# Transposes as plain matmuls with f32 results, and rounding corrected by several comparisons

## The chip, the cores and the metric

The kernel runs on the 8 cores of one Trainium2 chip (two dies of four cores). Every core runs the same program on its own data: four sequences, two cores to a sequence, each core owning half of its tokens. The time is the device time of the slowest core, in microseconds (us).

## The reference

A transformer layer with x of shape (4, 2048, 2048), 16 heads of width 128 and a hidden width of 5632:

```python
def _quant_input(x):
    s = 127.0 / jnp.clip(jnp.max(jnp.abs(x), axis=-1, keepdims=True), 1e-05, None)
    return jnp.clip(jnp.round(x * s), -128.0, 127.0) / s

# attention: q, k, v = layernorm(x) @ Wq, Wk, Wv
scores = jnp.einsum('bthd,bshd->bhts', q, k) * tril_mask
attn = softmax(scores / T ** 0.5)
x = x + (attn @ v) @ Wo

# feed-forward
xq = _quant_input(layernorm(x))
x1, x3 = split(xq @ w13.T)
inner = rmsnorm(square(relu(x1)) * x3) * norm_w
x = x + _quant_input(inner) @ w2.T
```

Both calls of `_quant_input` round an activation to integers, and these two roundings are what the change touches, beside every transpose.

## The kernel before

Each core keeps D = 2048 features and T = 2048 tokens of its sequence, of which the first TQ = 1024 are its own (NBQ = 8 tiles of 128 tokens). The stages follow one another, and each engine takes its instructions strictly in program order, with counting semaphores between engines.

1. Layernorm statistics and the normalised `lnx` (lines 133 to 225).
2. Attention, head by head (L261 to L431). Per head: projections q, k, v on TensorE (L280), copied out by ScalarE (L290); v is transposed in two rounds of 8 blocks of 128x128 (L308) into one PSUM bank of bf16 each, which VectorE copies to `vt` (L313, 128x1024); then for the query tiles j = 0 to 7 the scores (L334), two masks by VectorE (L345), the exponential by ScalarE (L355) and row sums (L371, L378); a reciprocal (L390), its broadcast (L396, L402), the product with `vt` (L421) and its scaling (L431). VectorE's masks of j = 0 stand right behind the two `vt` copies in its queue.
3. Output projection with Wo and the residual (L484, L497).
4. First quantisation (L531 to L618), for each of the 8 token tiles: two sums over the row on ScalarE (L542, L544), short statistics on VectorE, the normalised row `lntmp` (L565), its largest value (L570), the scaled value plus 0.5 `u1` (L584), a cast to int32 (L587) and back (L589) on ScalarE, then a comparison (L593) and a subtraction (L595) on VectorE, 16 transposes in two rounds (L611) and two copies into `xqfm` (L618). ScalarE's L542 of the next tile waits for L595 of this one.
5. First feed-forward product, gating and squares (L678 to L717).
6. Second quantisation (L776 to L814), for each of 16 halves of 128x2816 (8 tiles of two halves): scaled value plus 0.5 `u2` (L776, VectorE), cast to int32 (L780) and back to `fr2` (L782) on ScalarE, comparison (L788) and subtraction (L790) on VectorE, 22 transposes in rounds of 8, 8 and 6 (L805), three copies back into `arena` (L814). The third round reuses the bank of the first and waits for its copy. L776 of the next half stands behind the three copies in VectorE's queue.
7. Second feed-forward product and the residual (L868 to L890). The loads of `w2sl` wait until all of stage 6 is finished; those of `w13sl` wait in the same way for stage 4.

The identity `idp` is the moving operand of each transpose and the data is the stationary one, `t.transpose(out, data, idp)`.

Of the kernel before, what the change touches and what calls it, by code (L numbers as in the profile page):

```python
# [8 lines left out]
F32 = mybir.dt.float32  # L9
# [23 lines left out]
def build_program(T, D, H, F):  # L33
# [46 lines left out]
    rmsacc = sb0("rmsacc", [128, 16 * NBQ], F32)  # L80
    mxacc = sb0("mxacc", [128, 16 * NBQ], F32)
    PS = es0.enter_context(nc.psum_tensor("PS", [128, 4096], F32))
    PSb = PS[:].bitcast(BF16)

    (R_M, R_IS, R_NMIS, R_MX1, R_S1, R_RS1, R_SQRS1, R_RS,
     R_MX2, R_S2, R_RS2, R_RSS2, R_VAR, R_TMP, R_NRS1, R_NRS2) = range(16)
# [28 lines left out]
    def _(_sy):  # L115
# [135 lines left out]
        for h in range(H):  # L251
# [44 lines left out]

            for r in range(nrounds):
                n8 = min(8, NCS - r * 8)
                bco = (2 + (r % 2)) * 1024
                t.wait_ge(sS.h, ev_projevac)  # L300
                if r >= 2 and (h, r - 2) in ev_vt:
                    t.wait_ge(sV.h, ev_vt[(h, r - 2)])
                elif h >= 1 and (h - 1, r) in ev_vt:
                    t.wait_ge(sV.h, ev_vt[(h - 1, r)])
                ins = None
                for ii in range(n8):
                    i = r * 8 + ii
                    ins = t.transpose(PSb[:, bco + ii * 128: bco + ii * 128 + 128],  # L308
                                      vf[:, i * 128:(i + 1) * 128], idp[:])
                ins.then_inc(sT.h, 1)  # L310
                ev_trr = sT.inc()
                v.wait_ge(sT.h, ev_trr)
                v.tensor_copy(vt[:, r * 1024: r * 1024 + n8 * 128],  # L313
                              PSb[:, bco: bco + n8 * 128]).then_inc(sV.h, 1)
                ev_vt[(h, r)] = sV.inc()
            head_vt_done = sV.n

# [191 lines left out]
        wo_done_T = ev_womm[(NES - 1, NBQ - 1)]  # L509
        x1w_all = (dO[0].n, dO[1].n)  # L510

        esP5 = contextlib.ExitStack()
        x1t = esP5.enter_context(nc.sbuf_tensor("x1t", [128, 2 * D], F32))
        lntmp = esP5.enter_context(nc.sbuf_tensor("lntmp", [128, D], F32))
        u1 = esP5.enter_context(nc.sbuf_tensor("u1", [128, D], F32))
        xqt = esP5.enter_context(nc.sbuf_tensor("xqt", [128, D], BF16))
        it5 = esP5.enter_context(nc.sbuf_tensor("it5", [128, D], I32))

        ev_q1 = [0] * NBQ
        ev_ln2e = [0] * NBQ  # L520
# [3 lines left out]
        for tc in range(NBQ):  # L524
# [64 lines left out]
            s.copy(lntmp[:], it5[:]).then_inc(sS.h, 1)  # L589
            ev_kf = sS.inc()  # L590
            v.wait_ge(sS.h, ev_kf)
            cmp5 = it5[:].bitcast(F32)
            v.tensor_tensor(cmp5, lntmp[:], u1[:], op=ISGT)  # L593
            v.drain()
            v.tensor_tensor(xqt[:], cmp5, lntmp[:], op=SUB).then_inc(sV.h, 1)  # L595
            ev_q1[tc] = sV.inc()

            for r in range(nrt5):
                n8 = min(8, DC - r * 8)
                bco = (r % 2) * 1024  # L600
                t.wait_ge(sV.h, ev_q1[tc])
                if (tc, r - 2) in ev_xqe:
                    t.wait_ge(sV.h, ev_xqe[(tc, r - 2)])
                elif tc >= 1 and (tc - 1, r) in ev_xqe:
                    t.wait_ge(sV.h, ev_xqe[(tc - 1, r)])
                else:
                    t.wait_ge(sV.h, wo_done_v)
                ins = None
                for ii in range(n8):
                    c = r * 8 + ii  # L610
                    ins = t.transpose(PSb[:, bco + ii * 128: bco + ii * 128 + 128],  # L611
                                      xqt[:, c * 128:(c + 1) * 128], idp[:])
                ins.then_inc(sT.h, 1)
                ev_xqt = sT.inc()
                v.wait_ge(sT.h, ev_xqt)
                srcap = PSb[:, bco: bco + n8 * 128].rearrange("p (c w) -> p c w", w=128)
                dsta = xqfm[:].rearrange("p (c q) -> p c q", q=TQ)[:, r * 8: r * 8 + n8, tc * 128: tc * 128 + 128]
                v.tensor_copy(dsta, srcap).then_inc(sV.h, 1)  # L618
                ev_xqe[(tc, r)] = sV.inc()
# [2 lines left out]
        ph5_s = sS.n  # L622

        esP5.close()
        esX4.close()
        esR.close()
        esAR = contextlib.ExitStack()
        arena = esAR.enter_context(nc.sbuf_tensor("arena", [128, NBQ * F], BF16))
# [129 lines left out]
        u2 = esF65.enter_context(nc.sbuf_tensor("u2", [128, FH], F32))  # L758
        fr2 = esF65.enter_context(nc.sbuf_tensor("fr2", [128, FH], F32))
        it6 = esF65.enter_context(nc.sbuf_tensor("it6", [128, FH], I32))  # L760
        iqtm = esF65.enter_context(nc.sbuf_tensor("iqtm", [128, FH], BF16))
        ev_iqe = {}
        ev_iqt = {}
# [3 lines left out]
        for tc in range(NBQ):  # L767
            for fh in range(2):
                hf = tc * 2 + fh
                base6 = tc * F + fh * FH  # L770
                v.wait_ge(sV.h, ev_rows6[tc])
                if hf == 0:
                    v.wait_ge(sT.h, ffn1_T)
                    v.wait_ge(sS.h, ffn1_rms_last)
                v.drain()
                v.tensor_scalar(u2[:], arena[:, base6: base6 + FH], r2(tc, R_RSS2), 0.5,  # L776
                                op0=MUL, op1=ADD).then_inc(sV.h, 1)
                ev_u2v = sV.inc()
                s.wait_ge(sV.h, ev_u2v)
                s.copy(it6[:], u2[:])  # L780
                s.drain()
                s.copy(fr2[:], it6[:]).then_inc(sS.h, 1)  # L782
                ev_kf6 = sS.inc()
                v.wait_ge(sS.h, ev_kf6)
                if prev_hf is not None:
                    v.wait_ge(sT.h, ev_iqtr_last[prev_hf])
                cmp6 = it6[:].bitcast(F32)
                v.tensor_tensor(cmp6, fr2[:], u2[:], op=ISGT)  # L788
                v.drain()
                v.tensor_tensor(iqtm[:], cmp6, fr2[:], op=SUB).then_inc(sV.h, 1)  # L790
                ev_iqt[hf] = sV.inc()
                for r in range(nrt6):
                    n8 = min(8, HCH - r * 8)
                    bco = (r % 2) * 1024
                    t.wait_ge(sV.h, ev_iqt[hf])
                    if (hf, r - 2) in ev_iqe:
                        t.wait_ge(sV.h, ev_iqe[(hf, r - 2)])
                    elif prev_hf is not None and (prev_hf, r) in ev_iqe:
                        t.wait_ge(sV.h, ev_iqe[(prev_hf, r)])
                    else:  # L800
                        t.wait_ge(sV.h, ffn1_gated_last)
                    ins = None
                    for ii in range(n8):
                        c = r * 8 + ii
                        ins = t.transpose(PSb[:, bco + ii * 128: bco + ii * 128 + 128],  # L805
                                          iqtm[:, c * 128:(c + 1) * 128], idp[:])
                    ins.then_inc(sT.h, 1)
                    ev_tr = sT.inc()
                    ev_iqtr_last[hf] = ev_tr
                    v.wait_ge(sT.h, ev_tr)  # L810
                    srcap = PSb[:, bco: bco + n8 * 128].rearrange("p (c w) -> p c w", w=128)
                    dsta = arena[:, base6: base6 + FH].rearrange(
                        "p (c w) -> p c w", w=128)[:, r * 8: r * 8 + n8, :]
                    v.tensor_copy(dsta, srcap).then_inc(sV.h, 1)  # L814
                    ev_iqe[(hf, r)] = sV.inc()
                prev_hf = hf
# [158 lines left out]
```

## Time and profile before

| what | value |
|---|---|
| time, median of 2 runs | 3801.36 us (3728.02 to 3874.71) |
| profiled execution | 3750.94 us; span of its slowest core 3749.4 us |
| spans of the 8 cores | 3700.9 to 3749.4 us |
| TensorE busy | 2232.6 us (60% of the span) |
| VectorE busy | 901.0 us (24%) |
| ScalarE busy | 634.2 us (17%) |
| GpSimd busy | 113.1 us (3%) |
| chain that ended last | PE 47%, VectorE 19%, DMA 15%, ScalarE 10%, issue 5% |

The shares of busy time are averages over stages with very different limits, so the profile is best read stage by stage. "Granted clock" is the share of TensorE's full clock, 0.50 standing for 1.2 GHz and 1.00 for 2.4 GHz.

### The profile page before, as it was taken

The numbers are of one execution on the slowest core, as the hardware profiler recorded it, in microseconds if no ns is written. First come the engines' busy times: TensorE is split into PE (matmuls) and PEld (weight loads), VectorE is DVE, ScalarE is ACT, GpSimd is POOL, SyncE is SP. The second block draws the span as 40 slices with busy tenths as digits, with TensorE's granted clock in tenths as the row PEclk, the third lists the DMA queues.
The fourth block names the chain that finished last, engine by engine and source line by source line (L and its number), as shares of the span: only waits on it lengthen the run. The fifth ranks groups of instructions, "written<-read, shape, count | busy, mean of one in ns | idle before, by whom it ended". The sixth has DMA issues, their size and how long they took to land.

```text
span 3749.4 us, 35962 instructions; the slowest of 8 cores (3700.9 to 3749.4 us)
## 1 busy us (share of the span) xinstructions
PE 2232.6 (60%) x13868; PEld 1287.5 (34%) x14000; DVE 901.0 (24%) x1294; ACT 634.2 (17%) x1004; POOL 113.1 (3%) x111
## 2 busy tenths in 40 slices
PE   4107887778788777766003665555555660115998
PEld 1004444445444444422001222222222220114887
DVE  1651112221111222201352111111111115551000
ACT  0002222211111221100231111111111112220001
POOL 1000000000000000000000000000000000000000
PEclk7558888777888787889556877777778885556999
DMA  5531211111321111075214222222222200005864
GB/s 92 100 113 12 24 17 18 18 18 18 31 21 18 18 18 17 1 126 106 82 45 60 45 45 45 45 45 45 45 45 45 45 0 0 0 0 83 134 118 95
DMA packets 238903, 173.84 MB, mean 46 GB/s; under 512 B 104432, under 2 KB 219120, under 8 KB 237584
## 3 DMA queue, kind: packets, MB, share of 16 engines
q0 software_dynamic: 200720, 112.79, 23.2%
q1 hardware_dynamic: 38016, 58.74, 5.5%
q8 instruction: 115, 1.88, 0.2%
q14 instruction: 52, 0.43, 0.0%
HBM read 267.39 MB, written 16.78 MB: 76 GB/s over the span
## 4 chain that ended last, share of the span: by engine, by line
PE 47%; DVE 19%; DMA 15%; ACT 10%; issue 5%; ACTq 1%; DVEq 1%; SPq 1%; POOL 0%; POOLq 0%
PE PS L678 17%; PE PS L280 15%; DMA xrl<-x1sp 6%; DMA xts<-xtm 4%; PE PS L421 4%; DVE rzrow L390 3%; PE PS L371 3%; PE PS L334 2%; DMA xsl<-xfm 2%; ACT gt L698 2%; ACT Ebuf L355 2%; DVE mxacc L710 2%; DVE arena L707 2%; DVE gt L704 2%; PE PS L396 2%
## 5 line engine op out<-in xcount | busy, mean ns | idle before, releaser
L678 PE MATMUL PS<-w13sl,xqfm 128*128 128x512 bf16 x2759 | 651.2, 398 | 434.2 <-ACT gt L717 402.5
L280 PE MATMUL PS<-lnx,wqkv_sb 128*128 128x512 bf16 x2496 | 556.4, 383 | 61.6 <-DVE lnx L220 33.5
L678 PEld LDWEIGHTS PS<-w13sl,xqfm 128*128 128x128 bf16 x2816 | 284.0, 101 | 801.1 <-issue 499.3
L280 PEld LDWEIGHTS PS<-lnx,wqkv_sb 128*128 128x128 bf16 x2560 | 251.0, 98 | 363.3 <-issue 77.8
L868 PE MATMUL PS<-w2sl,arena 128*128 128x256 bf16 x2816 | 310.1, 274 | 31.0 <-DMA w2sl<-w2t 31.0
L868 PEld LDWEIGHTS PS<-w2sl,arena 128*128 128x128 bf16 x2816 | 276.4, 98 | 64.7 <-issue 31.3
L704 DVE TENSOR_TENSOR gt<-gt,PS 128x512 f32<-128x512 f32 x88 | 60.5, 688 | 906.6 <-ACT gt L698 906.6
L805 PE MATMUL PS<-idp,iqtm 128*128 128x128 bf16 x352 | 42.6, 308 | 271.7 <-DVE iqtm L790 270.2
L355 ACT ACTIVATE Ebuf<-PS 128x512 bf16<-128x512 f32 (+1 forms) x320 | 172.7, 554 | 154.2 <-DVE PS L345 97.6
L693 ACT ACTIVATE rsb<-PS,rows 128x512 bf16<-128x512 f32 x88 | 59.1, 672 | 694.9 <-PE PS L678 694.9
L334 PE MATMUL PS<-qf,kf 128*128 128x128 bf16 x1152 | 140.2, 275 | 51.9 <-ACT Ebuf L355 50.0
L313 DVE COPY vt<-PS 128x1024 bf16<-128x1024 bf16 x32 | 20.6, 686 | 593.0 <-PE PS L308 593.0
L484 PE MATMUL PS<-wosl,attnout 128*128 128x512 bf16 x501 | 121.4, 400 | 63.6 <-DVE stg L497 43.5
L371 PE MATMUL PS<-Ebuf,ones_c 128*1 128x128 bf16 x1152 | 120.8, 272 | 39.7 <-ACT Ebuf L355 30.6
L421 PE MATMUL PS<-Ebuf,vt 128*128 128x128 bf16 x1152 | 123.2, 253 | 27.5 <-DVE rzb L402 27.5
L611 PE MATMUL PS<-idp,xqt 128*128 128x128 bf16 x128 | 14.9, 308 | 205.0 <-DVE xqt L595 205.0
L805 PEld LDWEIGHTS PS<-idp,iqtm 128*128 128x128 bf16 x352 | 35.0, 141 | 279.5 <-issue 279.5
L396 PE MATMUL PS<-rzrow,ones1f 1*128 1x512 f32 x64 | 60.0, 1089 | 117.3 <-DVE rzrow L390 117.3
L290 ACT ACTIVATE qf<-PS 128x512 bf16<-128x512 f32 x32 | 19.1, 597 | 654.3 <-PE PS L280 654.3
L334 PEld LDWEIGHTS PS<-qf,kf 128*128 128x128 bf16 x1152 | 92.3, 120 | 95.4 <-issue 89.2
L421 PEld LDWEIGHTS PS<-Ebuf,vt 128*128 128x128 bf16 x1152 | 94.7, 116 | 52.2 <-issue 52.2
L371 PEld LDWEIGHTS PS<-Ebuf,ones_c 128*1 128x1 bf16 x1152 | 90.4, 103 | 61.7 <-issue 59.7
(104 smaller groups left out, 1724.8 us busy)
## 6 DMA issues: line engine op xcount, KB each, us to landing
w13sl<-w13t POOLq DMA_DIRECT2D x22, 2048.0 KB, 14.9
wqkv_sb<-wqkv POOLq DMA_DIRECT2D x48, 512.0 KB, 11.8
w2sl<-w2t POOLq DMA_DIRECT2D x8, 2816.0 KB, 22.0
xsl<-xfm SPq DMA_DIRECT2D x64, 256.0 KB, 2.6
xbbf<-xfm POOLq DMA_DIRECT2D x16, 512.0 KB, 6.4
xts<-xtm SPq DMA_DIRECT2D x32, 256.0 KB, 4.2
wosl<-wo POOLq DMA_DIRECT2D x4, 2048.0 KB, 24.4
x1sp<-stg SPq DMA_DIRECT2D x32, 256.0 KB, 3.6
```

The source lines that it names most:

```text
L280: ins = t.matmul(PS[:, bank * 512: bank * 512 + 512], wqkv_sb[:, base + wofs + c * 128: base + wofs + c * 128 + 128], lnx[:, c * T + tsl * ...
L334: ins = t.matmul(PS[:, bank * 512 + (uu % 4) * 128: bank * 512 + (uu % 4) * 128 + 128], kf[:, i * 128:(i + 1) * 128], qf[:, j * 128:(j + 1 ...
L355: s.activation(Ebuf[:, epar + secoff(j) + u0 * 128: epar + secoff(j) + u0 * 128 + wsl * 128], PS[:, bank * 512: bank * 512 + wsl * 128], A ...
L371: ins = t.matmul(PS[0:1, 3072:3072 + 128], ones_c[:], Ebuf[:, epar + secoff(j) + uu * 128: epar + secoff(j) + uu * 128 + 128], start=(uu = ...
L390: v.reciprocal(rzrow[0:1, :], Zsb[0:1, :]).then_inc(sV.h, 1)
L396: ins = t.matmul(PS[:, 2048 + qs * 512: 2048 + qs * 512 + 512], ones1f[:], rzrow[0:1, qs * 512: qs * 512 + 512], start=True, stop=True)
L421: ins = t.matmul(PS[:, j * 512: j * 512 + 128], vt[:, i * 128:(i + 1) * 128], rhs, start=(i == 0), stop=(i == NCS - 1))
L484: ins = t.matmul(PS[:, tc * 512: tc * 512 + 512], attnout[:, c * TQ + tc * 128: c * TQ + tc * 128 + 128], wosl[:, (esl % 2) * DC * 512 + c ...
L678: ins = t.matmul(PS[:, (bank0 + tloc) * 512: (bank0 + tloc) * 512 + 512], xqfm[:, c * TQ + tc * 128: c * TQ + tc * 128 + 128], w13sl[:, sl ...
L704: v.tensor_tensor(gt2[:], gt1[:], PS[:, tloc * 512: tloc * 512 + 512], op=MUL).then_inc(sV.h, 1)
L805: ins = t.transpose(PSb[:, bco + ii * 128: bco + ii * 128 + 128], iqtm[:, c * 128:(c + 1) * 128], idp[:])
L868: ins = t.matmul(PS[:, tc * 512: tc * 512 + ES2W], arena[:, tc * F + c * 128: tc * F + c * 128 + 128], w2sl[:, (e2 % 2) * HC * ES2W + c * ...
```

## The change

Every transpose becomes a plain matmul with the same operands, whose result is f32 and so takes two PSUM banks for a round of 8 blocks instead of one; the three kinds of copies (L313, L618, L814) read f32 instead of bf16. In both quantisations the single comparison is replaced by several: the first compares the value with k+1, k and k-1 and sums the three results, the second compares with k, k+1, k+2, k-1 and k-2 and sums the five. Each operation is an instruction of its own on VectorE over the whole tile, followed by a drain, in new f32 buffers f5a to f5c (128x2048) and f6a to f6c (128x2816). The buffers of the output projection are released before those of the first quantisation are placed. The core of the diff:

```diff
-                bco = (2 + (r % 2)) * 1024
+                bco = (2 + 2 * (r % 2)) * 512
...
-                    ins = t.transpose(PSb[:, bco + ii * 128: bco + ii * 128 + 128],
-                                      vf[:, i * 128:(i + 1) * 128], idp[:])
+                    ins = t.matmul(PS[:, bco + ii * 128: bco + ii * 128 + 128],
+                                   vf[:, i * 128:(i + 1) * 128], idp[:],
+                                   start=True, stop=True)
...
                 v.tensor_copy(vt[:, r * 1024: r * 1024 + n8 * 128],
-                              PSb[:, bco: bco + n8 * 128]).then_inc(sV.h, 1)
+                              PS[:, bco: bco + n8 * 128]).then_inc(sV.h, 1)
...
+        esX4.close()
         esP5 = contextlib.ExitStack()
...
+        f5a = esP5.enter_context(nc.sbuf_tensor("f5a", [128, D], F32))
+        f5b = esP5.enter_context(nc.sbuf_tensor("f5b", [128, D], F32))
+        f5c = esP5.enter_context(nc.sbuf_tensor("f5c", [128, D], F32))
...
-            cmp5 = it5[:].bitcast(F32)
-            v.tensor_tensor(cmp5, lntmp[:], u1[:], op=ISGT)
-            v.drain()
-            v.tensor_tensor(xqt[:], cmp5, lntmp[:], op=SUB).then_inc(sV.h, 1)
+            v.tensor_scalar(f5b[:], lntmp[:], 1.0, None, op0=ADD)
+            v.drain()
+            v.tensor_tensor(f5c[:], f5b[:], u1[:], op=ISGT)
+            v.drain()
+            v.tensor_tensor(f5a[:], lntmp[:], u1[:], op=ISGT)
+            v.drain()
+            v.tensor_tensor(f5a[:], f5a[:], f5c[:], op=ADD)
+            v.drain()
+            v.tensor_scalar(f5b[:], f5b[:], -2.0, None, op0=ADD)
+            v.drain()
+            v.tensor_tensor(f5c[:], f5b[:], u1[:], op=ISGT)
+            v.drain()
+            v.tensor_tensor(f5a[:], f5a[:], f5c[:], op=ADD)
+            v.drain()
+            v.tensor_scalar(f5a[:], f5a[:], -1.0, None, op0=ADD)
+            v.drain()
+            v.tensor_tensor(xqt[:], f5a[:], lntmp[:], op=SUB).then_inc(sV.h, 1)
...
-                cmp6 = it6[:].bitcast(F32)
-                v.tensor_tensor(cmp6, fr2[:], u2[:], op=ISGT)
-                v.drain()
-                v.tensor_tensor(iqtm[:], cmp6, fr2[:], op=SUB).then_inc(sV.h, 1)
+                v.tensor_tensor(f6a[:], fr2[:], u2[:], op=ISGT)
+                v.drain()
+                v.tensor_scalar(f6b[:], fr2[:], 1.0, None, op0=ADD)
+                v.drain()
+                v.tensor_tensor(f6c[:], f6b[:], u2[:], op=ISGT)
+                v.drain()
+                v.tensor_tensor(f6a[:], f6a[:], f6c[:], op=ADD)
+                v.drain()
+                v.tensor_scalar(f6b[:], f6b[:], 1.0, None, op0=ADD)
+                v.drain()
+                v.tensor_tensor(f6c[:], f6b[:], u2[:], op=ISGT)
+                v.drain()
+                v.tensor_tensor(f6a[:], f6a[:], f6c[:], op=ADD)
+                v.drain()
+                v.tensor_scalar(f6b[:], f6b[:], -3.0, None, op0=ADD)
+                v.drain()
+                v.tensor_tensor(f6c[:], f6b[:], u2[:], op=ISGT)
+                v.drain()
+                v.tensor_tensor(f6a[:], f6a[:], f6c[:], op=ADD)
+                v.drain()
+                v.tensor_scalar(f6b[:], f6b[:], -1.0, None, op0=ADD)
+                v.drain()
+                v.tensor_tensor(f6c[:], f6b[:], u2[:], op=ISGT)
+                v.drain()
+                v.tensor_tensor(f6a[:], f6a[:], f6c[:], op=ADD)
+                v.drain()
+                v.tensor_scalar(f6a[:], f6a[:], -2.0, None, op0=ADD)
+                v.drain()
+                v.tensor_tensor(iqtm[:], f6a[:], fr2[:], op=SUB).then_inc(sV.h, 1)
```

The transposes and copies of both quantisations change like those of `vt`.

## Rows read from the trace of the kernel before

**Rows 1.** Busy time by stage: attention, quantisation 1, first product, quantisation 2.

```profile
core 4: us, PE busy (x) PEld busy (x) DVE busy (x) ACT busy (x) POOL busy (x), PEclk, DMA share, GB/s
282.00:1592.00 1310.00, 1028.04 (x7168) 610.15 (x7232) 268.69 (x464) 269.45 (x481) 48.08 (x42) 0.82 0.18 18
...
1818.00:1998.00 180.00, 14.92 (x128) 13.01 (x128) 100.05 (x144) 67.66 (x65) 0.65 (x2) 0.50 0.13 47
1998.00:3105.00 1107.00, 651.25 (x2759) 284.03 (x2816) 184.43 (x281) 180.57 (x354) 25.03 (x22) 0.79 0.28 43
3105.00:3397.00 292.00, 42.61 (x352) 35.00 (x352) 166.65 (x159) 82.96 (x38) 0.17 (x1) 0.50 0.00 0
```

**Rows 2.** Timeline of one half (start, length, engine, line, idle before) in quantisation 2.

```profile
3139.59 1.69 DVE L776 TENSOR_SCALAR u<-arena,rows 128x2816 f32<-128x2816 bf16 x1
3141.37 2.54 ACT L780 CAST it<-u 128x2816 int32<-128x2816 f32 x1 [12.26 <-DVE u L776]
...
3146.68 3.09 DVE L788 TENSOR_TENSOR it<-fr,u 128x2816 f32<-128x2816 f32 x1 [5.40 <-ACT fr L782]
...
3153.19 2.75 PE L805 MATMUL PS<-idp,iqtm 128*128 128x128 bf16 x22 [14.71 <-DVE iqtm L790]
3154.31 0.69 DVE L814 COPY arena<-PS 128x1024 bf16<-128x1024 bf16 x1 [1.37 <-PE PS L805]
...
3155.16 0.69 DVE L814 COPY arena<-PS 128x1024 bf16<-128x1024 bf16 x1 [0.16 <-PE PS L805]
3156.05 0.56 DVE L814 COPY arena<-PS 128x768 bf16<-128x768 bf16 x1 [0.20 <-PE PS L805]
3156.70 1.69 DVE L776 TENSOR_SCALAR u<-arena,rows 128x2816 f32<-128x2816 bf16 x1
```

**Rows 3.** Groups by line and form: busy us, mean ns, idle before.

```profile
L790 DVE TENSOR_TENSOR iqtm<-it,fr 128x2816 bf16<-128x2816 f32 x16 | 49.5, 3092 | 1.2
...
L776 DVE TENSOR_SCALAR u<-arena,rows 128x2816 f32<-128x2816 bf16 x16 | 27.0, 1686 | 1.6
...
L402 DVE COPY rzb<-PS 128x1024 f32<-128x1024 f32 x16 | 19.6, 1224 | 65.7 <-PE PS L396 65.7
...
L595 DVE TENSOR_TENSOR xqt<-it,lntmp 128x2048 bf16<-128x2048 f32 x8 | 18.3, 2292 | 0.6
...
L584 DVE TENSOR_SCALAR u<-lntmp,rows 128x2048 f32<-128x2048 f32 x8 | 10.3, 1286 | 0.8
...
L170 DVE TENSOR_SCALAR rows<-PS 1x2048 f32<-1x2048 f32 x1 | 2.3, 2278 | 3.7 <-PE PS L163 3.7
```

**Rows 4.** Timeline of quantisation 1: copies, and what follows them on VectorE.

```profile
1848.40 0.69 DVE L618 COPY xqfm<-PS 128x1024 bf16<-128x1024 bf16 x1 [1.37 <-PE PS L611]
...
1849.25 0.69 DVE L618 COPY xqfm<-PS 128x1024 bf16<-128x1024 bf16 x1 [0.16 <-PE PS L611]
...
1851.30 0.15 DVE L547 TENSOR_SCALAR rows<-rows 128x1 f32<-128x1 f32 x1 [1.35 <-ACT lntmp L544]
```

**Rows 5.** Timeline of one head, from the transposes of v to the first exponential.

```profile
1055.20 1.05 PE L308 MATMUL PS<-idp,vf 128*128 128x128 bf16 x16 [1.00 <-ACT vf L290]
1055.91 1.29 DVE L313 COPY vt<-PS 128x1024 bf16<-128x1024 bf16 x2 [37.28 <-PE PS L308]
...
1056.09 0.50 PE L334 MATMUL PS<-qf,kf 128*128 128x128 bf16 x6
1057.11 0.29 DVE L345 TENSOR_TENSOR PS<-PS,tri_sb 128x128 f32<-128x128 f32 x1
...
1057.75 0.99 ACT L355 ACTIVATE Ebuf<-PS 128x256 bf16<-128x256 f32 x2 [2.81 <-DVE PS L345]
```

**Rows 6.** Stretches: a short head, a long head, and the moment of the transposes.

```profile
366.83:445.56 78.73, 61.38 (x449) 36.14 (x453) 16.80 (x29) 16.74 (x30) 4.03 (x5) 0.87 0.21 21
854.37:939.11 84.74, 67.33 (x448) 40.58 (x452) 16.80 (x29) 16.84 (x30) 3.43 (x4) 0.77 0.21 19
...
1055.10:1059.50 4.40, 2.47 (x34) 1.94 (x34) 2.77 (x9) 0.98 (x2) 0.00 (x0) 1.00 0.02 6
```

**Rows 7.** Timeline, the first product after quantisation 2.

```profile
3426.52 3.79 PE L868 MATMUL PS<-w2sl,arena 128*128 128x256 bf16 x17 [31.03 <-DMA w2sl<-w2t]
```

More of the change, by code:

```diff
@@ L82, in build_program @@
     PS = es0.enter_context(nc.psum_tensor("PS", [128, 4096], F32))
-    PSb = PS[:].bitcast(BF16)
     (R_M, R_IS, R_NMIS, R_MX1, R_S1, R_RS1, R_SQRS1, R_RS,
@@ L610, in _ @@
                     c = r * 8 + ii
-                    ins = t.transpose(PSb[:, bco + ii * 128: bco + ii * 128 + 128],
-                                      xqt[:, c * 128:(c + 1) * 128], idp[:])
+                    ins = t.matmul(PS[:, bco + ii * 128: bco + ii * 128 + 128],
+                                   xqt[:, c * 128:(c + 1) * 128], idp[:],
+                                   start=True, stop=True)
                 ins.then_inc(sT.h, 1)
@@ L615, in _ @@
                 v.wait_ge(sT.h, ev_xqt)
-                srcap = PSb[:, bco: bco + n8 * 128].rearrange("p (c w) -> p c w", w=128)
+                srcap = PS[:, bco: bco + n8 * 128].rearrange("p (c w) -> p c w", w=128)
                 dsta = xqfm[:].rearrange("p (c q) -> p c q", q=TQ)[:, r * 8: r * 8 + n8, tc * 128: tc * 128 + 128]
@@ L624, in _ @@
         esP5.close()
-        esX4.close()
         esR.close()
@@ L760, in _ @@
         it6 = esF65.enter_context(nc.sbuf_tensor("it6", [128, FH], I32))
+        f6a = esF65.enter_context(nc.sbuf_tensor("f6a", [128, FH], F32))
+        f6b = esF65.enter_context(nc.sbuf_tensor("f6b", [128, FH], F32))
+        f6c = esF65.enter_context(nc.sbuf_tensor("f6c", [128, FH], F32))
         iqtm = esF65.enter_context(nc.sbuf_tensor("iqtm", [128, FH], BF16))
@@ L804, in _ @@
                         c = r * 8 + ii
-                        ins = t.transpose(PSb[:, bco + ii * 128: bco + ii * 128 + 128],
-                                          iqtm[:, c * 128:(c + 1) * 128], idp[:])
+                        ins = t.matmul(PS[:, bco + ii * 128: bco + ii * 128 + 128],
+                                       iqtm[:, c * 128:(c + 1) * 128], idp[:],
+                                       start=True, stop=True)
                     ins.then_inc(sT.h, 1)
@@ L810, in _ @@
                     v.wait_ge(sT.h, ev_tr)
-                    srcap = PSb[:, bco: bco + n8 * 128].rearrange("p (c w) -> p c w", w=128)
+                    srcap = PS[:, bco: bco + n8 * 128].rearrange("p (c w) -> p c w", w=128)
                     dsta = arena[:, base6: base6 + FH].rearrange(
```

## The prediction

> **What bounds the kernel now.** I read the busy time by stage first, because the shares of the page average over stages with different limits. In attention and the first product TensorE leads; in the two quantisations it is nearly idle, at a granted clock of 0.50 (1.2 GHz), and VectorE and ScalarE share the time [rows 1]. Quantisation 1 takes 180 us and quantisation 2 takes 292 us. The question for each is whether its VectorE work lies beside something or on the path. The timeline of one half answers it [rows 2]: L776 runs, then ScalarE casts, and VectorE sits idle for 5.40 us until the second cast is done; L788 and L790 follow; only then do TensorE's 22 transposes start, having been idle for 14.71 us; the three copies drain them, and 0.09 us after the last copy's end (3156.61) L776 of the next half begins. The period is 3156.70 - 3139.59 = 17.11 us, and nothing in it runs beside anything of another half but a fraction of TensorE's rounds. So whatever is added to VectorE there lengthens the kernel one for one. The same holds for quantisation 1 between the second cast and L595, since the next tile's L542 waits for L595; after L595, VectorE's two copies lie beside ScalarE's two sums [rows 4]. The stage behind quantisation 2 gives no cover either: its weights are asked for only when the stage is done, and TensorE was idle for 31.03 us before L868 [rows 7].
>
> **The change, part by part.** Prices first. A two-tensor instruction on f32 costs 3.092 us over 2816 columns and 2.292 us over 2048, and the gap to it behind a drain is 1.2/16 = 0.6/8 = 0.075 us [rows 3]. For comparison the operation does not matter: L788 (a comparison) takes 3.09 us and L790 (a subtraction) 3.092 us [rows 2, 3]. An instruction with one tensor and f32 result costs 1.686 us over 2816 and 1.286 us over 2048 [rows 3]. The added ones read f32 from SBUF; the 2048 row does so too, and the 2816 row follows it in proportion although it reads bf16, so I take both. They also differ in having an immediate constant only and, some of them, in writing in place; the upper bound for that is one column at a time, 2.278 us for 2048 (L170, which reads PSUM) and 3.092 for 2816.
>
> 1. Quantisation 2, each of 16 halves. Before: 2 two-tensor instructions. After: 5 comparisons, 4 additions and 1 subtraction, so 10 two-tensor ones, and 5 with one tensor. Added: 8 x 3.092 = 24.74, 5 x 1.686 = 8.43, 13 gaps x 0.075 = 0.98, together 34.14 us. Times 16: 546.3 us, all on the path as shown.
>
> 2. Quantisation 1, each of 8 tiles. Before 2 two-tensor instructions; after 6, and 3 with one tensor. Added: 4 x 2.292 = 9.17, 3 x 1.286 = 3.86, 7 x 0.075 = 0.53, together 13.55 us. Times 8: 108.4 us, on the path.
>
> 3. The copies. An f32 copy of 128x1024 out of PSUM costs 1.224 us [rows 3] where the bf16 one costs 0.69 us [rows 2, 4]. For 768 columns the slope between 1024 and 2048 ((2.278 - 1.224)/1024 = 1.03 ns a column) gives 0.96 us. In quantisation 2 the first copy starts at 3154.31 and the third ends at 3156.61, 2.30 us; with f32 they stand back to back, 2 x 1.224 + 0.96 + 2 x 0.07 = 3.55 us. The third round of transposes waits for the first copy; before, the third copy could start 1.05 us behind the first one's end (3155.00 to 3156.05), and now that is 3154.31 + 1.22 + 1.05 = 3156.58, ahead of the second copy's end at 3156.83, so it adds nothing. Added: 1.25 x 16 = 20.0 us. In quantisation 1 the copies would end at 1848.40 + 2 x 1.224 + 0.07 = 1850.92, while L547 behind them waits until 1851.30 for ScalarE [rows 4]: hidden by 0.4 us, except in the last tile, which has no next one: +1 us. Without that cover it would be 8 us. In attention the two `vt` copies go from 1.29 to 2.5 us, and the masks of j = 0 are queued right behind them; TensorE has its scores ready at 1056.6, VectorE starts the masks at 1057.11 with no idle time, and ScalarE waits for them [rows 5]. The rest of the head hangs on these exponentials, so each head gets 2 x (1.224 - 0.69) = 1.07 us longer: 17 us over 16 heads. If the head absorbs it later, it is 0.
>
> 4. The matmuls in place of transposes. They stream the same 128 columns of the identity: in attention 16 transposes took 1.05 us and six plain matmuls right behind them 0.50 us, of which the larger part is the last one's own length [rows 5]. I take no difference. The upper bound is that each takes twice its step, which at the low clock adds some 0.86 us to a round of 8 (22 took 2.75 us, of which the start of the third round waits), 2.6 us a half, 41 us in quantisation 2 and about 14 us in attention. Below nothing is possible too, by the clock; that is a rival below.
>
> The Trainium skill (Perfetto Trace Analysis, "Transposes") advises the transpose and not a standard matmul, since it skips the arithmetic. It states no price, and by it alone the sum could only grow; the rows show none for the step from one column block to the next.
>
> 5. Releasing the buffers of the output projection earlier and the wider PSUM rounds cost nothing: no wait is added, and the loads into the new places already wait for the end of that stage.
>
> Sum: 546.3 + 108.4 + 20.0 + 1 + 17 = 692.7 us. The profiled execution took 3750.94 us, so 4443.6 us. It lies 1.3% under the median of the two runs (3801.36), which differ by 147 us between themselves; from the median the same sum gives 4494, and from the lower run 4421.
>
> **The rivals.**
>
> The clock rises. In attention the granted clock differs between heads: 0.87 in one of 78.73 us, 0.77 in one of 84.74 us, with the same work [rows 6]; the mean is 1310/16 = 81.9 us [rows 1]. If plain matmuls kept the clock up where transposes did not, every head could be like the short one: -3.1 x 16 = -50 us. In quantisation 2 the first copy would start as soon behind the first transpose as in attention (1055.91 - 1055.20 = 0.71 us at clock 1.00 [rows 5, 6], against 3154.31 - 3153.19 = 1.12 us): -7 us for 16 halves. Total 4387 us. For it: the clock was at 0.50 throughout both quantisations. Against it: TensorE works there for 2.75 of 17.11 us, and will for 2.75 of some 52 us, and in attention the transposes are 1.05 us of 82, and the clock stood at 1.00 while they ran. Chance 10%.
> The Trainium skill (TensorE: Matmul & The Clock Gate, "Part 4: PE-mode transpose") states this rule, that transposes do not count as activity for the clock. By that rule and these rows the gain is at most the one worked out; no stretch of this trace is long enough in transposes to prove it.
>
> The one-tensor instructions run at one column a cycle, for the immediate or for writing in place: 24 x (2.278 - 1.286) + 80 x (3.092 - 1.686) = 24 + 112 = 136 us more, 4580 us. Against it: L584 reads and writes f32 in SBUF at the higher rate. Chance 8%.
>
> Not slower: the added VectorE work is hidden. Place: the two quantisations; mechanism: VectorE's new instructions fall into time in which it idles. In a half it idles for 5.40 + 1.37 + 0.16 + 0.20 = 7.13 us; all of that filled 16 times would give back 114 us and leave 4330 us, still far slower. It would come within 2% only if some 618 of the 693 us were hidden, which needs quantisation to run beside the matmuls of the first product; then 3790 us. The order of each engine's queue forbids it: the scales need the maxima of the whole product. Chance 1%.
>
> **How the numbers follow.** Forecast as worked out (spread of the starting run and of the small terms: 4410 to 4500) 80%; clock 10%; slow one-tensor instructions 8%; hidden 1%; the rest 1%. Predicted 4444 us. The range reaches to the clock's case below and to the slow instructions above, 4385 to 4580. All cases but the hidden one are slower by over 2%, which is about what a measurement of this kernel can tell from no change: slower 0.985, same 0.01, faster 0.005.
>
> **What would show it.** In the profile after: ten two-tensor instructions of 3.09 us and five of 1.69 us in each half, a period of about 52.5 us (17.1 + 34.1 + 1.25), quantisation 2 lasting some 858 us and quantisation 1 some 289 us; copies of 1.22 and 0.96 us; heads about 1.1 us longer, with the `vt` copies back to back and no idle time before the masks; the first and second product unchanged; VectorE's busy time near 901 + 655 + 16 x 1.5 + 8 x 1.1 + 16 x 1.1 = 1605 us. One-tensor instructions at 2.3 and 3.1 us would show the second rival, a granted clock above 0.50 in the quantisations or heads under 80 us the first. The prediction is wrong if VectorE overlaps instructions that I take as serial, or if the long pauses of TensorE change the clock of the products behind them.

## The result and the profile after

| | before | changed |
|---|---|---|
| median of all runs | 3751.59 us (10 runs) | 4420.92 us (11 runs) |
| lowest to highest | 3728.02 to 3874.71 us | 4413.84 to 4620.68 us |
| profiled execution | 3750.94 us | 4420.6 us, span 4419.1 us |

The ratio of the changed kernel to the one before is 1.1825, with a 95% interval of 1.1788 to 1.1861. In some executions of any version one die is granted a lower clock and takes some per cent longer; ratios here leave those out. The forecast was 4444 us in a range of 4385 to 4580, and started from the profiled execution of before, 3750.94 us.

The page's first part, of the changed kernel:

```profile
span 4419.1 us, 36490 instructions; the slowest of 8 cores (4379.4 to 4419.1 us)
## 1 busy us (share of the span) xinstructions
PE 2241.2 (51%) x13868; PEld 1300.6 (29%) x14000; DVE 1575.1 (36%) x1558; ACT 634.4 (14%) x1004; POOL 113.1 (3%) x111
```

TensorE and ScalarE do the same work as before; VectorE's busy time rose from 901.0 to 1575.1 us, by 674 us, and the time of the profiled execution by 670 us. The busy time by stretch shows where, quantisation 1 first and then quantisation 2 (the columns are those of [rows 1]):

```profile
1831.47:2118.86 287.39, 14.92 (x128) 13.02 (x128) 210.71 (x200) 67.66 (x65) 0.56 (x1) 0.50 0.08 29
3240.40:4072.66 832.26, 42.58 (x352) 34.96 (x352) 703.59 (x304) 81.19 (x32) 0.00 (x0) 0.50 0.00 0
```

TensorE's and ScalarE's busy times in both are those of [rows 1] to within 2 us, and the granted clock is 0.50 as it was. Cut at the same events in both traces, the stages compare as follows (attention from the first L280, which is L279 after, to the load of Wo; quantisation 1 from the first load of `x1t` to the load of `w13sl`; quantisation 2 from the first L776, which is L796 after, to the load of `w2sl`):

| stage | before | after | difference | forecast | difference, mean of the 8 cores |
|---|---|---|---|---|---|
| up to attention | 282.5 | 285.6 | +3.1 | 0 | +4.6 |
| attention | 1310.3 | 1335.8 | +25.5 | +17 | +12.4 |
| output projection | 226.8 | 210.1 | -16.7 | 0 | -4.5 |
| quantisation 1 | 178.3 | 287.4 | +109.1 | +109.4 | +108.7 |
| first product | 1124.3 | 1121.5 | -2.8 | 0 | -2.5 |
| quantisation 2 | 274.6 | 832.3 | +557.7 | +566.3 | +557.6 |
| second product | 352.6 | 346.4 | -6.2 | 0 | -2.3 |

Before, after and their difference are those of the slowest core, which is core 4 in both profiles. The last column shows what of them belongs to that core alone: the quantisations grew alike on all eight cores, while attention grew by 12.4 us on average and the output projection hardly changed.

A half of quantisation 2 in the timeline, from the last comparison on, answers to [rows 2]:

```profile
4004.37 3.09 DVE L829 TENSOR_TENSOR f6c<-f6b,u 128x2816 f32<-128x2816 f32 x1
4007.54 3.09 DVE L831 TENSOR_TENSOR f6a<-f6a,f6c 128x2816 f32<-128x2816 f32 x1
4010.71 1.63 DVE L833 TENSOR_SCALAR f6a<-f6a 128x2816 f32<-128x2816 f32 x1
4012.41 3.09 DVE L835 TENSOR_TENSOR iqtm<-f6a,fr 128x2816 bf16<-128x2816 f32 x1
...
4015.75 1.86 PE L850 MATMUL PS<-idp,iqtm 128*128 128x128 bf16 x16 [48.59 <-DVE iqtm L835]
4016.87 3.23 DVE L860 CAST arena<-PS 128x1024 bf16<-128x1024 f32 x3 [1.37 <-PE PS L850]
...
4018.24 0.80 PE L850 MATMUL PS<-idp,iqtm 128*128 128x128 bf16 x6 [0.62 <-DVE arena L860]
4020.19 1.69 DVE L796 TENSOR_SCALAR u<-arena,rows 128x2816 f32<-128x2816 bf16 x1
```

VectorE's instructions stand one behind another, TensorE has been idle for 48.59 us (14.71 before), and the third round of matmuls starts behind the first copy and is done before the second copy ends. The first and the last start of the line that opens a half give the period, before and after:

```profile
L776 DVE TENSOR_SCALAR u<-arena,rows x16: 1685/1686/1687, 3122.2 to 3379.1; 128x2816 f32<-128x2816 bf16 x16
L796 DVE TENSOR_SCALAR u<-arena,rows x16: 1685/1686/1687, 3240.4 to 4020.2; 128x2816 f32<-128x2816 bf16 x16
```

(4020.2 - 3240.4)/15 = 51.99 us, against (3379.1 - 3122.2)/15 = 17.13 us for L776 before: 34.86 us more in each half.

The groups by line and form have the prices (mean ns of one behind the busy time), with the changed kernel's instructions beside those of [rows 3]:

```profile
L807 DVE TENSOR_TENSOR f6a<-fr,u 128x2816 f32<-128x2816 f32 x16 | 49.5, 3093 | 86.7 <-ACT fr L802 86.7
...
L313 DVE CAST vt<-PS 128x1024 bf16<-128x1024 f32 x32 | 37.7, 1219 | 587.7 <-PE PS L307 587.7
...
L809 DVE TENSOR_SCALAR f6b<-fr 128x2816 f32<-128x2816 f32 x16 | 26.0, 1627 | 1.2
...
L612 DVE TENSOR_TENSOR xqt<-f5a,lntmp 128x2048 bf16<-128x2048 f32 x8 | 18.3, 2292 | 0.6
...
L860 DVE CAST arena<-PS 128x768 bf16<-128x768 f32 x16 | 15.3, 956 | 0.0
...
L604 DVE TENSOR_SCALAR f5b<-f5b 128x2048 f32<-128x2048 f32 x8 | 9.8, 1227 | 0.6
```

### The profile page after: what moved, and what is told of

Same layout as the page of the kernel before. It is cut to its first block, busy times and chain, and to the rows that moved or that the text cites. A ratio compares the mean times of both kernels' runs of the same rounds, so it can differ in the third digit from the quotient of the medians.

```text
span 4419.1 us, 36490 instructions; the slowest of 8 cores (4379.4 to 4419.1 us)
## 1 busy us (share of the span) xinstructions
PE 2241.2 (51%) x13868; PEld 1300.6 (29%) x14000; DVE 1575.1 (36%) x1558; ACT 634.4 (14%) x1004; POOL 113.1 (3%) x111
## 4 chain that ended last, share of the span: by engine, by line
PE 39%; DVE 32%; DMA 13%; ACT 8%; issue 5%; DVEq 1%; ACTq 1%; SPq 1%; POOL 0%; POOLq 0%
PE PS L695 15%; PE PS L279 12%; DMA xrl<-x1sp 5%; PE PS L421 3%; DMA xts<-xtm 3%; DVE rzrow L390 2%; PE PS L371 2%; PE PS L334 2%; DMA xsl<-xfm 2%; ACT gt L715 1%; ACT Ebuf L355 1%; DVE mxacc L727 1%; DVE arena L724 1%; DVE gt L721 1%; PE PS L396 1%
## 5 line engine op out<-in xcount | busy, mean ns | idle before, releaser
L279 PE MATMUL PS<-lnx,wqkv_sb 128*128 128x512 bf16 x2496 | 551.4, 380 | 62.6 <-DVE lnx L219 34.6
L279 PEld LDWEIGHTS PS<-lnx,wqkv_sb 128*128 128x128 bf16 x2560 | 249.9, 98 | 360.4 <-issue 63.4
L313 DVE CAST vt<-PS 128x1024 bf16<-128x1024 f32 x32 | 37.7, 1219 | 587.7 <-PE PS L307 587.7
L628 PE MATMUL PS<-idp,xqt 128*128 128x128 bf16 x128 | 14.9, 309 | 310.1 <-DVE xqt L612 310.1
L800 ACT CAST it<-u 128x2816 int32<-128x2816 f32 x16 | 40.6, 2537 | 706.5 <-DVE u L796 706.5
L936 DVE TENSOR_TENSOR ost<-ost,xrl 128x256 f32<-128x256 f32 x64 | 27.2, 425 | 317.6 <-DMA xrl<-x1sp 279.8
## 6 DMA issues: line engine op xcount, KB each, us to landing
w13sl<-w13t POOLq DMA_DIRECT2D x22, 2048.0 KB, 14.9
```

Source lines behind the costliest of these rows:

```text
L279: ins = t.matmul(PS[:, bank * 512: bank * 512 + 512], wqkv_sb[:, base + wofs + c * 128: base + wofs + c * 128 + 128], lnx[:, c * T + tsl * ...
```

## The experiments

Theory 1 says that every added VectorE instruction of the quantisations is on the path, and the f32 copies where nothing covers them. The rivals say that part of it is hidden, or that the plain matmuls act by themselves, through the clock (theory 2) or through their own length (theory 3). Stages are cut as in the table above and averaged over the 8 cores of the profiled execution. Ratios are to the kernel before, run on the same chip, which took about 3738 us.

### The comparisons alone

The comparisons of the changed kernel, with the transposes and copies of before:

```diff
-                    ins = t.matmul(PS[:, bco + ii * 128: bco + ii * 128 + 128],
-                                   vf[:, i * 128:(i + 1) * 128], idp[:],
-                                   start=True, stop=True)
+                    ins = t.transpose(PSb[:, bco + ii * 128: bco + ii * 128 + 128],
+                                      vf[:, i * 128:(i + 1) * 128], idp[:])
```

(and the same for `xqt` and `iqtm`)

> The comparisons as in the changed kernel, all transposes and copies as in the kernel before. Theory 1 (every added VectorE instruction lies on the path): 16 halves x (8 x 3.092 + 5 x 1.627 + 13 x 0.075 = 33.85 us) + 8 tiles x 13.5 us = 542 + 108 = 650 us over the kernel before, ratio 1.173. Rival: part of it is hidden, and the rest of the 670 us between the profiles comes from the transposes; then under 600 us.

Measured: ratio 1.1725 (1.1687 to 1.1764), 645 us on 3738. This is the forecast of theory 1 and excludes that a noticeable part is hidden: of some 682 us by the ratio (0.1825 x 3738), 645 belong to the comparisons. The stages say it more sharply. Quantisation 1 grew by 107.5 us and quantisation 2 by 542.6 us, where 108 and 542 were expected, and attention did not grow (1308.8 us after 1309.3).

### The transposes alone

The other half of the change: the comparison as before in both quantisations, everything else changed. Against the changed kernel:

```diff
-                v.tensor_tensor(f6a[:], fr2[:], u2[:], op=ISGT)
-                v.drain()
-                v.tensor_scalar(f6b[:], fr2[:], 1.0, None, op0=ADD)
...
-                v.tensor_tensor(iqtm[:], f6a[:], fr2[:], op=SUB).then_inc(sV.h, 1)
+                cmp6 = it6[:].bitcast(F32)
+                v.tensor_tensor(cmp6, fr2[:], u2[:], op=ISGT)
+                v.drain()
+                v.tensor_tensor(iqtm[:], cmp6, fr2[:], op=SUB).then_inc(sV.h, 1)
```

> The changed transposes and f32 copies everywhere, the comparisons as in the kernel before. Theory 1 (only the copies on the path cost): 16 heads x 1.07 us + 16 halves x 0.93 us (three copies took 3.23 us together in the profile after, against 2.30 us) + 1 us = 33 us over the kernel before, some 0.9%. Theory 2 (plain matmuls also raise the granted clock): 50 us less than that, so 17 us under the kernel before. Theory 3 (a plain matmul takes twice the step of a transpose): 88 us over it.

Measured: 3758.16 and 3759.78 us, some 20 us above the kernel before; two values are too few for an interval. That is 13 us under theory 1, 37 us above theory 2 and 68 us under theory 3. The stages show where theory 1 is right and where it is not. Quantisation 2 grew by 14.9 us, which is the growth of its three copies (16 x 0.93 us) and nothing else. Quantisation 1 grew by 0.8 us, so its copies are hidden but for the last tile, as the forecast had it. Attention grew by 10.6 us instead of 17. The next experiments look at attention.

### Only the transposes of v

```diff
-                bco = (2 + (r % 2)) * 1024
+                bco = (2 + 2 * (r % 2)) * 512
-                    ins = t.transpose(PSb[:, bco + ii * 128: bco + ii * 128 + 128],
-                                      vf[:, i * 128:(i + 1) * 128], idp[:])
+                    ins = t.matmul(PS[:, bco + ii * 128: bco + ii * 128 + 128],
+                                   vf[:, i * 128:(i + 1) * 128], idp[:],
+                                   start=True, stop=True)
-                              PSb[:, bco: bco + n8 * 128]).then_inc(sV.h, 1)
+                              PS[:, bco: bco + n8 * 128]).then_inc(sV.h, 1)
```

> Only the transposes of v are plain matmuls with f32 copies; all else as before. Theory 1: each head 1.07 us longer, 17 us in all, the attention stage 1327 us instead of 1310. Theory 2: heads near 79 us, attention 1275 us or less. Rival 4: the 25.5 us by which the attention stage grew between the two profiles is all caused by the change, and it appears here too, with attention at 1336 us.

Measured: ratio 1.0044 (1.0015 to 1.0072), 16 us, with an interval of 6 to 27 us. The attention stage took 1324.1 us on average, 14.8 us more than before, and 1331.6 us on its longest core. So theory 1 holds about in size, a clock that keeps heads near 79 us does not, and the rival by which the whole 25.5 us come from the change (1336 us) does not either. The timeline of one head of the changed kernel shows the mechanism, against [rows 5]:

```profile
1066.23 2.36 DVE L313 CAST vt<-PS 128x1024 bf16<-128x1024 f32 x2 [36.56 <-PE PS L307]
...
1066.41 0.50 PE L334 MATMUL PS<-qf,kf 128*128 128x128 bf16 x6
1068.51 0.29 DVE L345 TENSOR_TENSOR PS<-PS,tri_sb 128x128 f32<-128x128 f32 x1
...
1069.14 0.99 ACT L355 ACTIVATE Ebuf<-PS 128x256 bf16<-128x256 f32 x2 [3.88 <-DVE PS L345]
```

The masks start 2.28 us behind the first copy's start, where it was 1.20 us. Averaged over the heads and the 8 cores, from the starts of L431 and L345 in each trace, the way from a head's evacuation (its last VectorE instruction, L431) to the masks of the next head is 39.09 us before and 39.01 us with the comparisons alone; with f32 copies it is 40.08 us in the changed kernel, in the one with only its transposes, and in this one. That is 0.99 us more than in the kernel before and 1.07 us more than with the comparisons alone, where 1.07 was forecast. From the masks to the reciprocal (L390) it is 20.96 us before and 20.77, 20.70 and 20.96 us in those three: no loss, and in two of them a small gain. A whole head grew by 0.78, 0.64 and 0.84 us, and the attention stage by 12.4, 10.6 and 14.8 us. The 25.5 us of the table above are partly those of one core: the profiled core is the one of the eight with the longest heads (83.47 us; the other seven 82.15 to 82.55).

### v projected first

The v projection comes before q and k, and the transposes and copies stand between the projections of q and k, where VectorE has nothing to do:

```diff
-            for wofs, width, dst in ((0, TQ, qf), (D, T, kf), (2 * D, T, vf)):
+            for wofs, width, dst in ((2 * D, T, vf), (0, TQ, qf), (D, T, kf)):
+                if dst is qf:
+                    ev_vevac = sS.n
+                if dst is kf:
+                    for r in range(nrounds):
...
+                        t.wait_ge(sS.h, ev_vevac)
...
-            for r in range(nrounds):
...
+            t.wait_ge(sS.h, ev_projevac)
```

> The kernel before, with the projection of v made first and its transposes and copies placed between the projections of q and k, so that VectorE copies vt while TensorE works on k. Theory 1 (the copies delay the masks of j = 0): the masks start some 1.2 us earlier in every head, 16 x 1.2 = 19 us less than the kernel before. If the copies were not on the path: no change (0 us).

> The same new place of the v transposes, but as plain matmuls with f32 copies. Theory 1: the copies are hidden in either form, so the time equals that of the bf16 version with v first (0 us between them, 19 us less than the kernel before). Theory 2 or 3 (the matmuls act through the clock or through their own length): a difference to that version remains, 15 us or more either way.

Measured: ratio 0.991 (0.9881 to 0.9939) with bf16 transposes and 0.9906 (0.9878 to 0.9934) with plain matmuls and f32 copies. Two things follow. Here TensorE's part still stands in a dense stretch of TensorE work while the copies are hidden, and matmuls with f32 copies cost what transposes with bf16 copies cost; so in the old place the price of that part lay in the copies. And the gain, 34 us, is nearly double of what was expected. Attention of one core, before, with v first in bf16, and with v first in f32 (busy time by stretch, core 1 of each):

```profile
277.00:1581.00 1304.00, 1028.72 (x7232) 609.70 (x7230) 268.13 (x464) 269.70 (x481) 48.07 (x42) 0.82 0.18 18
```

```profile
287.00:1549.00 1262.00, 991.57 (x7232) 579.73 (x7230) 269.49 (x464) 268.82 (x481) 48.09 (x42) 0.87 0.18 18
```

```profile
285.00:1552.00 1267.00, 996.23 (x7232) 583.01 (x7230) 286.21 (x463) 268.89 (x481) 48.09 (x42) 0.87 0.18 18
```

The same 7232 matmuls keep TensorE busy for 37 and 32 us less, at a granted clock of 0.87 instead of 0.82. Averaged over heads and cores (v first in bf16), the way from evacuation to masks fell from 39.09 to 38.34 us, 12 us over 16 heads. That is less than the copies' 1.3 us: the first scores of a head start when they did, 38.0 us behind the evacuation, since the transposes still stand in front of them among the projections, and the masks now start 0.38 us behind those scores instead of 1.05. The way from masks to reciprocal fell from 20.96 to 19.57 us: 22 us which no copy explains. Over that stretch the granted clock is 0.66 on average before and 0.80 with v first. The rest of the head became 0.34 us shorter, so that the attention stage fell by 40.0 us (1309.3 to 1269.3) on average, while the ratio, which goes by the slowest core, gives 34.

### A pause in front of the masks

To tell whether the early start itself keeps the clock up, one or two copies of 1.22 us were put between the first scores and their masks in the f32 version with v first:

```diff
+                    if j == 0:
+                        v.wait_ge(sT.h, ev_Sb[(h, j, bch)])
+                        v.tensor_copy(rzb[:], PS[:, 1024:2048])
```

> The f32 version with v projected first, and one more VectorE copy of 128x1024 f32 (1.22 us, result overwritten later) between the scores of j = 0 and their masks, in every head. Theory P (the start of the masks counts one for one and nothing else): from evacuation to masks 38.34 -> 39.6 us a head, from masks to reciprocal unchanged at 19.5 us, the kernel 1.22 x 16 = 20 us slower than without the pause, ratio 0.996 to the kernel before. Theory C (the early scores gained a further 1.4 us a head because the granted clock was still high, and a pause loses it): from masks to reciprocal back to 20.9 us, the kernel 42 us slower, ratio 1.002.

> The same with two such copies (2.5 us), so that the masks start later behind the scores than in the changed kernel. Theory P: from evacuation to masks 40.9 us, from masks to reciprocal 19.5 us, the kernel 40 us slower than without the pause, ratio 1.001. Theory C: from masks to reciprocal 20.9 us or more, the kernel 62 us slower, ratio 1.007. If the clock mattered only up to a first threshold, both pauses give the same length from masks to reciprocal.

With one copy there is no ratio, and mainly the trace, of an execution of 3760.25 us, is used; with two copies the ratio is 1.0016 (0.9985 to 1.0048), which holds theory P's 1.001 and not theory C's 1.007. The stretches inside a head do not follow theory P, though. From masks to reciprocal it took 20.91 us with one copy, which is theory C's number, but 19.98 us with two, where theory C expected 20.9 or more and theory P 19.5. The averages over heads and cores, in the order of how late the masks of j = 0 start behind the head's first scores:

| version | masks behind first scores, us | granted clock, masks to reciprocal | masks to reciprocal, us |
|---|---|---|---|
| v first, bf16 | 0.38 | 0.80 | 19.57 |
| v first, f32 | 0.38 | 0.80 | 19.42 |
| before | 1.05 | 0.66 | 20.96 |
| v first, f32, one pause | 1.52 | 0.65 | 20.91 |
| changed kernel | 2.12 | 0.65 | 20.77 |
| v first, f32, two pauses | 2.82 | 0.73 | 19.98 |

TensorE's scores show it in the groups by line and form (mean ns of one): without a pause (core 1), with one copy and with two (core 4).

```profile
L339 PE MATMUL PS<-qf,kf 128*128 128x128 bf16 x1152 | 125.9, 249 | 75.6 <-ACT Ebuf L360 57.9 <-ACT kf L314 15.9
```

```profile
L339 PE MATMUL PS<-qf,kf 128*128 128x128 bf16 x1152 | 140.9, 276 | 68.9 <-ACT Ebuf L363 50.8 <-ACT kf L314 15.9
```

```profile
L339 PE MATMUL PS<-qf,kf 128*128 128x128 bf16 x1152 | 137.1, 272 | 69.8 <-ACT Ebuf L365 51.6 <-ACT kf L314 15.9
```

Theory P (the start of the masks counts and nothing else) falls: one pause of 1.22 us made the heads 3.2 us longer, 82.05 us against 78.85 us (each the average of six cores, without the two that had the longest heads). Theory C is right that a pause goes with a lower clock, but not that a longer one loses more: the second copy, which put the masks another 1.3 us behind the scores, left the heads as long as they were (81.97 us on average of six cores). The stretch is shorter where its clock is higher, to within 0.2 us. What decides that clock stays open. These runs show only that its level moves with the start of the masks, and not in one direction.

### Fusing the constant into the comparison

```diff
-            v.tensor_scalar(f5b[:], lntmp[:], 1.0, None, op0=ADD)
-            v.drain()
-            v.tensor_tensor(f5c[:], f5b[:], u1[:], op=ISGT)
+            v.scalar_tensor_tensor(f5c[:], lntmp[:], 1.0, u1[:], op0=ADD, op1=ISGT)
```

(and so for every constant, in both quantisations)

> The changed kernel, but each constant is added inside the comparison by one instruction with two tensors and a constant, so that the 5 (3) one-tensor instructions of a half (tile) are gone and the result is the same. If the fused form costs what the two-tensor instruction costs (3.09 and 2.29 us): 16 x 5 x (1.627 + 0.075) + 8 x 3 x (1.25 + 0.075) = 136 + 32 = 168 us less than the changed kernel, so about 510 us over the kernel before, ratio 1.136. If the fused form is slower per column, the gain shrinks.

Measured: ratio 1.1386 (1.1298 to 1.1474), expected 1.136. The fused instruction has the price of the plain one, from the groups by line and form:

```profile
L803 DVE SCALAR_TENSOR_TENSOR f6c<-fr,u 128x2816 f32<-128x2816 f32 x16 | 49.5, 3092 | 1.2
```

So the one-tensor instructions were on the path one for one too: taking them away gave back 0.044 x 3738 = 164 us of the 168 expected. By stage it is 31.2 us in quantisation 1 and 136.6 us in quantisation 2, together 167.8 us.

### Rounding by addition of a constant

Adding 1.5 x 2^23 (MAGIC, 12582912) to an f32 value makes a sum so large that f32 has no bits left for a fraction, so that the addition itself rounds to an integer. Taking the sum from the constant gives that integer with its sign turned, which is what `iqtm` held before as well. What becomes of values halfway between two integers was not looked at. Two instructions stand in place of the scaled value, the casts, the comparison and the subtraction:

```diff
-                v.tensor_scalar(u2[:], arena[:, base6: base6 + FH], r2(tc, R_RSS2), 0.5,
-                                op0=MUL, op1=ADD).then_inc(sV.h, 1)
...
-                s.copy(it6[:], u2[:])
-                s.drain()
-                s.copy(fr2[:], it6[:]).then_inc(sS.h, 1)
...
-                v.tensor_tensor(cmp6, fr2[:], u2[:], op=ISGT)
-                v.drain()
-                v.tensor_tensor(iqtm[:], cmp6, fr2[:], op=SUB).then_inc(sV.h, 1)
+                v.tensor_scalar(u2[:], arena[:, base6: base6 + FH], r2(tc, R_RSS2), MAGIC,
+                                op0=MUL, op1=ADD)
+                v.drain()
+                v.tensor_scalar(iqtm[:], u2[:], -1.0, MAGIC, op0=MUL, op1=ADD).then_inc(sV.h, 1)
```

(and the same in quantisation 1)

> The kernel before, but rounding by adding and subtracting 1.5 x 2^23 in two one-tensor instructions on VectorE, with no casts on ScalarE and no comparison. A half: 17.1 us less two casts, comparison and subtraction (2.54 + 2.54 + 3.09 + 3.09 + gaps 0.5) plus one instruction of 1.63 + 0.07 us, so about 7.1 us; 16 x 10.1 = 161 us. A tile of quantisation 1: 8.8 - 1.4 = 7.4 us less, 8 x 7.4 = 59 us. Together 220 us less than the kernel before, ratio 0.941. If the quantisations were bound by something else than this chain, less.

> Both: rounding by addition of a constant and v projected first. If the two gains add: 220 + 19 = 239 us less than the kernel before, ratio 0.936.

Measured: ratio 0.9408 (0.937 to 0.9447) with the new rounding alone, and 0.9323 (0.9277 to 0.9369) together with v first, expected 0.941 and 0.936. A half in the timeline of the first of the two:

```profile
3103.60 1.69 DVE L768 TENSOR_SCALAR u<-arena,rows 128x2816 f32<-128x2816 bf16 x1
3105.43 1.63 DVE L773 TENSOR_SCALAR iqtm<-u 128x2816 bf16<-128x2816 f32 x1
...
3107.31 2.75 PE L788 MATMUL PS<-idp,iqtm 128*128 128x128 bf16 x22 [4.47 <-DVE iqtm L773]
3108.43 0.69 DVE L797 COPY arena<-PS 128x1024 bf16<-128x1024 bf16 x1 [1.37 <-PE PS L788]
...
3110.83 1.69 DVE L768 TENSOR_SCALAR u<-arena,rows 128x2816 f32<-128x2816 bf16 x1
```

The period is 7.23 us instead of 17.11. With the new rounding alone quantisation 1 fell by 58.6 us and quantisation 2 by 158.2 us, where 59 and 161 were expected. Both versions are faster than the kernel before; the second is the fastest that was run, and takes 253 us (0.0677 x 3738) off it. That is the 220 us expected of the rounding and the 34 us measured for v first; the 19 us expected for v first were too few here too.

## Why the prediction was right

**Every added VectorE instruction of the quantisations is on the path.** Right, shown by the comparisons alone (+645 us) and from the other side by the fused form and the new rounding, which gave back what they left out. The steps of the sum, against what was measured:

- Quantisation 2 was put at 566.3 us and measured at 557.7. Of the 0.5 us a half too much, 0.30 us come from the one-tensor instructions, taken at 1.686 us from L776 and measured at 1.627; L776 multiplies by a value from memory, which the new ones don't. Another 0.3 us come from the three copies: 3.23 us together instead of 3.55, since they overlap a little at their ends.
- Quantisation 1 was put at 109.4 us and measured at 109.1. The one-tensor instructions were 0.06 us cheaper here as well (1.227 us). The copies were hidden behind ScalarE's sums, as the 0.8 us of the transposes alone show.
- Attention was put at 17 us. The masks did start about 1.07 us later in each head (0.99 against the kernel before), but two of the three versions won 0.2 to 0.3 us back before the reciprocal, so that the stage grew by 10.6 to 14.8 us on average. The forecast took all of the delay as lasting. The profiled core grew by 25.5 us, for the reason given above.
- No difference between a plain matmul and a transpose: right. The groups of both kernels show the same mean in quantisation 2, before and after:

```profile
L805 PE MATMUL PS<-idp,iqtm 128*128 128x128 bf16 x352 | 42.6, 308 | 271.7 <-DVE iqtm L790 270.2
L850 PE MATMUL PS<-idp,iqtm 128*128 128x128 bf16 x352 | 42.6, 307 | 828.9 <-DVE iqtm L835 818.9
```

**What missed.** The sum made 692.7 us of what was 669.7 between the two profiled executions, some 674 on the average of their cores, and some 682 by the ratio. Some 9 us of the difference to the profiles lie in quantisation 2; the largest part, 16.7 us, is in the output projection, whose work the change does not touch, and the 8.5 us by which attention on that core grew more than forecast cancel half of it. The starting value was a choice: the profiled execution (3750.94 us) lies near the some 3738 us of the later runs, while the median of the two runs on hand would have given 4494 us, still in the range. The profiled core of before needed 233.5 us from its last evacuation to the first row sum, and 216.8 us after; but over the eight cores the average was 218.7 before and 214.1 after, and from 215.0 to 222.5 us in the other runs. It is the spread between cores of a stage that waits for its loads (4% of the chain that ended last is DMA xts<-xtm, before), taken at its worst core in the profile of before. VectorE's busy time was forecast at 1605 us and is 1575.1: that sum wrongly counted the gaps behind the drains (0.075 x 264 = 20 us) as busy, and the cheaper one-tensor instructions make 6 us more. The 3790 us given for fully hidden work do not follow from the prediction's own numbers, which give 4444 - 618 = 3826 us; nothing rests on them.

**The rivals.** The clock: the granted clock stayed at 0.50 in the quantisations, the first copy of a half still starts 1.12 us behind the first matmul (4016.87 - 4015.75), heads did not shorten, and v first gave the same time with matmuls as with transposes. The Trainium skill (TensorE: Matmul & The Clock Gate, "Part 4: PE-mode transpose") says that a transpose does not count as work of TensorE for the clock in the same way as a matmul; no run here shows a gain from replacing them. One-tensor instructions at one column a cycle: no, 1.227 us for 2048 columns, in place or not. The Trainium skill (VectorE: DVE Perf Modes, "The perf-mode tier table") gives 1227 ns for this instruction on f32 in SBUF; the trace agrees to the nanosecond. Hidden VectorE work: excluded by the comparisons alone. A plain matmul of twice the step: excluded by the some 20 us of the transposes alone, where 88 were expected for it, and by the 1.86 us that the first 16 matmuls of a half took, where 22 transposes had taken 2.75 us.

## What to carry to other kernels

Where a stage is a chain in which each engine waits for the one before, an instruction added to any of them costs its full length times its count, and the sum can be made to within a few per cent from the rows of similar instructions; look there first for instructions to leave out. The form of a transpose mattered here only through the type of its result, since the copy of 128x1024 out of PSUM took 1.22 us in f32 and 0.69 us in bf16, and only where something waits behind that copy. Before a rounding is tuned, its form is worth a thought: two VectorE instructions of 1.69 and 1.63 us did here what had taken 12.95 us of scaling, two casts, a comparison and a subtraction.

## What was not expected of the hardware

- With v projected first the granted clock between the masks and the reciprocal was 0.80 on average instead of 0.66, and that stretch was 1.4 us a head shorter, beside the 0.75 us from the earlier masks. A pause of one copy took that back, and one of two copies took back only part of it. The cause of this order was not found.
- An instruction with one tensor and a scalar read from memory takes some 60 ns longer than the same with a constant: 1286 against 1227 ns for 2048 columns, 1686 against 1627 ns for 2816. It is not the number of operations: with the new rounding both instructions multiply and add, and the one that reads no scalar from memory takes 1627 ns:

```profile
L768 DVE TENSOR_SCALAR u<-arena,rows 128x2816 f32<-128x2816 bf16 x16 | 27.0, 1686 | 1.6
L773 DVE TENSOR_SCALAR iqtm<-u 128x2816 bf16<-128x2816 f32 x16 | 26.0, 1627 | 2.6 <-issue 0.5
```

- The fused instruction with two tensors and a constant costs the same as the plain one with two tensors, 3092 ns for 2816 columns.
